# Loading x ahead of the first weight chunk, and a new order of calls, in a cross-attention kernel on eight cores

## The chip, the cores and the metric

The kernel runs on one Trainium2 chip, on all 8 NeuronCores at once. Each core works on two of the 16 batches and on its own copy of all weights; the cores do not talk to each other. On a core five engines run side by side, each with its own queue of instructions in program order: TensorE (PE), VectorE (DVE), ScalarE (ACT), GpSimd (POOL) and SyncE (SP, which issues most DMAs). They wait for each other by semaphores. The metric is the time on the device in microseconds of the slowest core.

## The reference

Two cross-attention modules share the query side x (256 rows of 512 features per batch). Module a reads `ctx_512`, module v reads `fside_BxSxS_0` (both 256 rows of 256 features). Their outputs and x are added, and a normalised linear layer with a residual follows:

```
x1n = ln(x) * g1 + b1;  x2n = ln(ctx) * g2 + b2          # per module
q = x1n @ Wq + bq;  k = x2n @ Wk + bk;  v = x2n @ Wv + bv
out_m = softmax(q @ k.T * scale) @ v @ Wo + bo
y = out_a + out_v + x
result = (ln(y) * g + b) @ fc_W + fc_b + y
```

## The kernel before, in words

All is in float32. Rows lie in tiles of 128: a core has four tiles of x (n = 0 to 3, two for each batch b) and four of each context. The query and key weights are joined first: M = Wq Wk^T of each module, so that the scores are z1 M z2^T with the normalised inputs z1 and z2. `joined_weights(m, e)` is the e-th quarter (a chunk of 128 of the 512 inner columns, 385 KB) of that product for module m: four matmuls into the four banks `prod`, as soon as that chunk of `qk` has been loaded. `turn_z1(b)` transposes the two normalised tiles of batch b on TensorE (eight transposes into the banks `turn`).

Around it, x of batch b goes this way: SP loads it (`load_x`, 512 KB), DVE computes mean and variance (`x_moments`), POOL the inverse deviation (`rstd_x`), DVE the normalised rows (`norm_x`), TensorE the transposes (`turn_z1`), and ACT and DVE split the result into a high and a low part (`hi_z1`, `lo_z1`), since the following products run as three passes in the faster fp32r form. The contexts go the same way: `load_ctx`, `ctx_moments`, `rstd_ctx`, `norm_ctx`, `turn_z2`, `evict_z2`. `project_batch` and `project` compute t = M^T z1^T; `scores(k)`, `exp`, `normalise`, `turn_probs`, `context` and `output` do the attention of pair k = 2m + b; `output_weights` joins Wv and Wo; `linear` is the last layer. Bias terms are collected on the side: ACT scales chunks (`bias_product`, `query_product`), POOL adds them up (`sum_bias_products`, `sum_products`), and `key_term` on TensorE needs the sums.

Nothing schedules at run time. The order of the calls at the end of each engine's block is written out by hand, and each call holds its own waits; an engine that waits holds back all calls behind it. Eleven matmuls on a tile of ones (`warm_up`) stand at the head of TensorE's queue. The loads leave SP in the order of its calls, all in one queue, with no wait ahead of the first twelve:

```
load_qk(0, 0)
load_x(0)
load_qk(0, 1)
```

`turn_z1(0)` waits for `z1_ready` of both tiles of batch 0; `joined_weights(m, e)` waits for `qk_loaded[m][e]`; `turn_z2(0)` waits for all four `z2_ready` of module 0; `key_term(0)` for three sums (`u_sums`). `turn_probs(k)` waits for `probs_ready` (by `normalise(k)` on ACT), `constant_row(0)` for `row_lo_done[0]` (POOL's `lo_row(0)`).

Of the kernel before, what the change touches and what calls it, by code (L numbers as in the profile page):

```python
# [32 lines left out]
def build(nc, a):  # L33
# [4 lines left out]
    DC, EC, D2C = D // P, E // P, D2 // P  # L38
# [20 lines left out]
    with ctx:  # L59
# [156 lines left out]
        def _(sp):  # L216
            def load_qk(m, e):
                sp.dma_start(qk[m][:, e, :], a[f"qk{m}"][e * P:(e + 1) * P, :]).then_inc(qk_loaded[m][e], 16)

            def load_x(b):  # L220
                sp.dma_start(x_in[:, b * T:(b + 1) * T, :].rearrange("p t d -> p (t d)"),
                             x_rows[b]).then_inc(x_loaded[b], 16)
# [19 lines left out]
            def store(n):  # L242
                b, t = divmod(n, T)
                for i, (_, cols) in enumerate(columns(n)):
                    sp.wait_ge(out_ready, n + i + 1)
                    sp.dma_start(out_rows[b, :, t * D + cols.start:t * D + cols.stop], y[:, n, cols]).then_inc(stored, 16)


            load_qk(0, 0)
            load_x(0)  # L250
            load_qk(0, 1)
            load_qk(0, 2)
            load_qk(0, 3)
# [10 lines left out]
            load_vo(1, 0)  # L264
            load_vo(1, 1)
            load_fc()
            for n in range(4):
                store(n)
            sp.wait_ge(stored, 16 * (TILES + 1))


# [1 line left out]
        def _(pe):  # L273
# [189 lines left out]

            warm_up()
            joined_weights(0, 0)
            joined_weights(0, 1)
            turn_z1(0)
            joined_weights(0, 2)
            joined_weights(0, 3)
            project_batch(0, 0)  # L470
# [9 lines left out]
            turn_z2(1)  # L480
            joined_weights(1, 3)
            scores(0)
            scores(1)
            project(2)
            project(3)
            key_term(1)
            row_terms()
            turn_z2(2)
            turn_z2(3)
            row_term_columns()  # L490
            output_weights(0)
            scores(2)
            scores(3)
            output_weights(1)
            turn_probs(0)
            turn_probs(1)
            output_weights(2)
            turn_probs(2)
            turn_probs(3)
            output_weights(3)  # L500
            context(0)
            context(2)
            context(1)
            context(3)
            constant_row(0)
            output(0)
            output(1)
            output(2)
            turn_y(0)
            output(3)  # L510
            constant_row(1)
            turn_y(1)
            linear(0)
            turn_y(2)
            linear(1)
            turn_y(3)
            linear(2)
# [4 lines left out]
        def _(act):  # L522
# [101 lines left out]
            load_vectors()  # L624
            bias_product(0, 0)
            bias_product(0, 1)
            for k in range(DC):
                hi_z1(0, k)
            bias_product(0, 2)
            hi_M(0, 0)  # L630
            hi_M(0, 1)
            hi_M(0, 2)
# [2 lines left out]
            query_product(0, 1)  # L635
            query_product(0, 2)
            query_product(0, 3)
            bias_product(0, 3)
            for k in range(DC):
                hi_z1(1, k)  # L640
            bias_product(1, 0)
            bias_product(1, 1)
            evict_t(0)
            evict_t(1)
            bias_product(1, 2)
            bias_product(1, 3)
            evict_z2(0)
            evict_z2(1)
            hi_M(1, 0)
# [3 lines left out]
            query_product(1, 0)  # L653
            query_product(1, 1)
            query_product(1, 2)
            query_product(1, 3)
            hi_fc(0)
            hi_fc(1)
            row_terms()
            evict_z2(2)  # L660
            evict_z2(3)
            exp(0)
            exp(1)
            hi_fc(2)
            hi_fc(3)
            normalise(0)
            normalise(1)
            hi_WA(0)
            exp(2)
            exp(3)  # L670
            evict_probs(0)
            evict_probs(1)
            hi_WA(1)
            normalise(2)
            normalise(3)
            evict_probs(2)
            evict_probs(3)
            hi_WA(2)
            hi_WA(3)
            hi_c(0)  # L680
            hi_c(1)
            hi_row(0)
            hi_c(2)
            hi_c(3)
            constant_row(0)
            hi_row(1)
            centre_y(0)
            hi_y(0)
            centre_y(1)
            hi_y(1)  # L690
            constant_row(1)
            centre_y(2)
            hi_y(2)
            centre_y(3)
            hi_y(3)
# [3 lines left out]
        def _(dve):  # L699
# [114 lines left out]
            def shift_row(i):  # L814

                k = WA_ORDER[i]
                m, j = divmod(k, D2C)
                dve.wait_ge(WA_full, i + 1)
# [45 lines left out]


            constants()
            scaled_gains()
            x_moments(0)
            norm_x(0)
            for k in range(DC):  # L870
                lo_z1(0, k)
# [6 lines left out]
            for k in range(DC):  # L878
# [8 lines left out]
            lo_M(1, 3)  # L887
            row_max(0)
            norm_ctx(1)
            row_max(1)  # L890
            output_row(0, 0)
            output_row(0, 1)
            output_row(0, 2)
            output_row(0, 3)
            key_term(1)
            evict_t(2)
            evict_t(3)
            row_terms()
            exp_biases(0)
            exp_biases(1)  # L900
            invert(0)
            invert(1)
            lo_fc(0)
            lo_WA(0)
            lo_fc(1)
            row_max(2)
            exp_biases(2)
            row_max(3)
            exp_biases(3)
            output_row(1, 0)  # L910
            invert(2)
            output_row(1, 1)
            invert(3)
            output_row(1, 2)
            output_row(1, 3)
            shift_row(0)
            lo_WA(1)
            shift_row(1)
            lo_fc(2)
            lo_fc(3)  # L920
            linear_row(0)
            linear_row(1)
            linear_row(2)
            linear_row(3)
            lo_WA(2)
            shift_row(2)
            lo_WA(3)
            shift_row(3)
            lo_c(0)
            lo_c(1)  # L930
            lo_c(2)
            lo_c(3)
            residual(0)
            y_moments(0)
            residual(1)
            y_moments(1)
            residual(2)
            lo_y(0)
            y_moments(2)
            residual(3)  # L940
            lo_y(1)
            y_moments(3)
            result(0)
            lo_y(2)
            result(1)
            lo_y(3)
            result(2)
            result(3)

# [2 lines left out]
        def _(pool):  # L952
# [72 lines left out]
            lo_row(0)  # L1025
            residual_row(0)
            residual_row(1)
            rstd_y(0)
            residual_row(2)
            lo_row(1)  # L1030
            rstd_y(1)
            residual_row(3)
            rstd_y(2)
            add_linear_row(0)
            rstd_y(3)
            for n in range(1, 4):
                add_linear_row(n)


# [29 lines left out]
```

## Time and profile before

| | |
|---|---|
| median of 3 runs | 100.14 us (99.98 to 100.38) |
| profiled execution | 100.22 us, of which the span of the slowest core (core 5) is 98.3 us |
| other cores | 97.5 to 98.3 us |
| busy on core 5 | PE 92.5 us (94%), DVE 59.3, ACT 41.6, POOL 29.8 |
| DMA | 10.62 MB, nearly all in the first 35 us |

The span runs from the first to the last instruction of a core; the rest of the time lies around it. Busy times of the engines overlap. TensorE's share says that the kernel is close to one long TensorE queue, so what matters in the rows is where TensorE waits, and for what. In the rows a matmul in float32 counts as two (each is done in two passes), and its duration reaches past the start of the next one, so the distance between starts tells more than the durations.

### The profile page before, as it was taken

What the parts mean: (1) busy time and instruction counts of PE and PEld (TensorE: products, weight loads), DVE (VectorE), ACT (ScalarE), POOL (GpSimd) and SP (SyncE); (2) the same over time, 40 slices, a digit from 0 to 9 for tenths busy, and PEclk for the clock granted to TensorE, in tenths of its full rate; (3) what the DMA queues carried; (4) which work ended last, traced back from release to release, by engine and by line L of the source; (5) the groups of instructions that cost most, each with busy time, mean ns of one, the idle gap of its engine ahead of it and who ended that gap; (6) DMA issues with size and microseconds to landing.
All of it is one profiled execution on the core that took longest, in us unless ns stands there. A gap on an engine that the chain in (4) does not pass through costs nothing.

```text
span 98.3 us, 1350 instructions; the slowest of 8 cores (97.5 to 98.3 us)
## 1 busy us (share of the span) xinstructions
PE 92.5 (94%) x452; PEld 73.0 (74%) x452; DVE 59.3 (60%) x128; ACT 41.6 (42%) x92; POOL 29.8 (30%) x44
## 2 busy tenths in 40 slices
PE   5993999998999999999999999999999999999990
PEld 5983688987978888765684646488878888788880
DVE  1006458595685899954329999996326656553331
ACT  5112259407088850047972996144532040642000
POOL 6001100496229192000000000001384993498000
DMA  0989989999999500000000000000000000011332
GB/s 16 299 210 324 283 262 306 331 380 299 301 348 298 208 1 0 0 7 0 0 0 0 0 0 0 0 0 0 7 0 0 0 0 0 0 54 56 113 122 92
DMA packets 4477, 10.62 MB, mean 108 GB/s; under 512 B 499, under 2 KB 755, under 8 KB 4470
## 3 DMA queue, kind: packets, MB, share of 16 engines
q1 hardware_dynamic: 4326, 10.51, 33.7%
q8 instruction: 4, 0.07, 0.3%
q10 hardware_dynamic: 144, 0.02, 0.1%
q14 instruction: 3, 0.02, 0.1%
HBM read 9.48 MB, written 1.05 MB: 107 GB/s over the span
## 4 chain that ended last, share of the span: by engine, by line
PE 79%; DVE 8%; DMA 7%; POOL 2%; issue 1%; ACT 0%; SPq 0%; POOLq 0%
PE prod L275 37%; PE turn L275 35%; DMA x_in<-in_x_dram 7%; DVE z1T L701 1%; DVE z L745 1%; DVE ctx_bn L737 1%; DVE x_bn L723 1%; PE turn L305 1%; PE turn L358 1%; POOL ctx_rstd L975 1%; DVE z L731 1%; PE prod L358 1%; PE prod L443 1%; PE prod L404 1%; PE turn L404 1%; PE turn L443 1%
## 5 line engine op out<-in xcount | busy, mean ns | idle before, releaser
L275 PE MATMUL prod<-qk 128*128 128x258 f32 x64 | 15.1, 384 | 1.5 <-DMA qk<-in_qk_dram 1.5
L275 PEld LDWEIGHTS prod<-qk 128*128 128x128 f32 x64 | 11.7, 190 | 3.3 <-DMA qk<-in_qk_dram 1.9
L275 PE MATMUL turn<-z1T,M 128*128 128x256 f32 (+1 forms) x72 | 12.3, 326 | 0.4 <-DVE z1T L701 0.4
L275 PEld LDWEIGHTS turn<-z1T,M 128*128 128x128 f32 x72 | 10.5, 188 | 1.8 <-issue 0.6
L954 POOL TENSOR_TENSOR row_parts<-c_row,row_parts 128x512 fp32r<-128x512 f32 x1 | 1.3, 1268 | 30.9 <-ACT row_parts L527 30.9
L957 POOL TENSOR_TENSOR u_prod<-u_prod 128x514 f32<-128x514 f32 x6 | 7.1, 1190 | 4.4 <-ACT u_prod L527 4.1
L275 PE MATMUL turn<-vo 128*128 128x512 f32 x16 | 7.3, 597 | 0.0
L527 ACT ACTIVATE z1T<-turn 128x256 fp32r<-128x256 f32 (+1 forms) x10 | 3.6, 433 | 8.4 <-PE turn L305 6.8
L275 PE MATMUL prod<-vo 128*128 128x512 f32 x16 | 7.2, 592 | 0.0
L527 ACT ACTIVATE u_prod<-qk 128x257 f32<-128x257 f32 x8 | 3.9, 522 | 6.0 <-DMA qk<-in_qk_dram 6.0
L275 PE MATMUL turn<-fc,M 128*128 128x512 f32 x24 | 6.1, 403 | 0.0
L795 DVE SCALAR_TENSOR_TENSOR c_row<-vo,c_row 128x512 f32<-128x512 f32 x8 | 6.0, 750 | 0.1
L275 PE MATMUL prod<-WA,z1T 128*128 128x512 f32 x24 | 6.0, 400 | 0.0
L701 DVE TENSOR_TENSOR z1T<-turn,z1T 128x256 fp32r<-128x256 f32 (+1 forms) x10 | 4.2, 472 | 3.0 <-ACT z1T L527 3.0
L275 PE MATMUL prod<-fc,M 128*128 128x256 f32 (+1 forms) x36 | 6.0, 320 | 0.0
L275 PE MATMUL turn<-WA,z1T 128*128 128x512 f32 x24 | 5.9, 395 | 0.0
L1008 POOL TENSOR_TENSOR x_in<-x_in,c_row 128x512 f32<-128x512 f32 x4 | 5.1, 1292 | 2.2 <-ACT c_row L527 2.2
L275 PE MATMUL turn<-ones 128*128 128x128 f32 x22 | 4.7, 404 | 1.1 <-DVE ones L856 1.1
L1013 POOL TENSOR_TENSOR z<-z,f_row 128x512 f32<-128x512 f32 x4 | 5.1, 1297 | 1.9 <-ACT f_row L527 1.9
L275 PEld LDWEIGHTS prod<-fc,M 128*128 128x128 f32 x36 | 5.1, 188 | 0.5
L275 PEld LDWEIGHTS turn<-WA,z1T 128*128 128x128 f32 x24 | 4.5, 188 | 1.1
L275 PEld LDWEIGHTS turn<-ones 128*128 128x128 f32 x22 | 4.5, 314 | 1.1 <-DVE ones L856 1.1
(119 smaller groups left out, 168.0 us busy)
## 6 DMA issues: line engine op xcount, KB each, us to landing
qk<-in_qk_dram SPq DMA_DIRECT2D x8, 385.0 KB, 10.5
vo<-in_vo_dram SPq DMA_DIRECT2D x4, 770.0 KB, 16.4
x_in<-in_x_dram SPq DMA_DIRECT2D x2, 512.0 KB, 8.5
fcW<-in_L_xattn_fc_W_dram SPq DMA_DIRECT2D x1, 1024.0 KB, 17.4
out_dram<-z SPq DMA_DIRECT2D x3, 256.0 KB, 2.1
z<-in_ctx_dram SPq DMA_DIRECT2D x1, 512.0 KB, 13.3
z<-in_fside_BxSxS_dram SPq DMA_DIRECT2D x1, 512.0 KB, 14.7
out_dram<-z SPq DMA_DIRECT2D x2, 128.0 KB, 1.7
```

The lines of the kernel that those rows point to most:

```text
L275: return nc.tensor.matmul(out, l, r, start=start, stop=stop)
L305: last = nc.tensor.transpose(z1T_banks[k][:, n * P:(n + 1) * P], z1[:, n, k * P:(k + 1) * P], ident[:])
L358: last = nc.tensor.transpose(z2T_banks[k][:, n * P:(n + 1) * P], z2[:, m, n, j * P:(j + 1) * P], ident[:])
L404: last = nc.tensor.transpose(s_banks[k][:, kt * S + t * P:kt * S + (t + 1) * P], probs[:, k, t, kt * P:(kt + 1) * P], ident[:])
L443: last = nc.tensor.transpose(y_banks[n][:, c * P:(c + 1) * P], yn[:, n, c * P:(c + 1) * P], ident[:])
L527: return nc.scalar.activation(out, in_, ACT.Identity if "bias" in kw else ACT.Copy, **kw)
L701: return nc.vector.tensor_tensor(out, in_, h.bitcast(F32), ALU.subtract)
L795: nc.vector.scalar_tensor_tensor(c_row[:], vo[m][:, e, KW:], vo[m][:, e, BV:BV + 1], c_row[:], ALU.mult, ALU.add).then_inc(c_parts, 1)
L954: return nc.gpsimd.tensor_tensor(out, in_, h.bitcast(F32), ALU.subtract)
L957: return nc.gpsimd.tensor_tensor(out, a, b, ALU.add)
L1008: nc.gpsimd.tensor_tensor(x_in[:, n, :], x_in[:, n, :], c_row[:], ALU.add).then_inc(res_ready, 1)
L1013: nc.gpsimd.tensor_tensor(y[:, n, :], y[:, n, :], f_row[:], ALU.add).then_inc(yf_ready, 1)
```

## The change

SP issues the load of x of batch 0 ahead of the first weight chunk, and TensorE does `turn_z1(0)` between chunks 0 and 1 instead of after chunk 1. Behind that, the calls of all four compute engines stand in a new order; no call is added or dropped, and none changes its work. One wait differs: `shift_row` on DVE waits for ACT's high part of the same bank instead of for TensorE alone. The names `store(0)` to `store(3)` are written out, which moves all later line numbers by 2 or more.

The diff, cut to the loads, TensorE's queue and the parts of DVE and POOL up to the middle:

```diff
+            load_x(0)
             load_qk(0, 0)
-            load_x(0)
             load_qk(0, 1)
...
             joined_weights(0, 0)
+            turn_z1(0)
             joined_weights(0, 1)
-            turn_z1(0)
             joined_weights(0, 2)
...
             scores(0)
+            turn_z2(2)
+            project(2)
+            row_terms()
+            project(3)
+            turn_z2(3)
+            key_term(1)
+            row_term_columns()
             scores(1)
-            project(2)
-            project(3)
-            key_term(1)
-            row_terms()
-            turn_z2(2)
-            turn_z2(3)
-            row_term_columns()
             output_weights(0)
+            output_weights(1)
             scores(2)
+            turn_probs(0)
+            output_weights(2)
             scores(3)
-            output_weights(1)
-            turn_probs(0)
             turn_probs(1)
-            output_weights(2)
+            output_weights(3)
             turn_probs(2)
-            turn_probs(3)
-            output_weights(3)
             context(0)
             context(2)
+            turn_probs(3)
             context(1)
...
             x_moments(1)
+            ctx_moments(0)
             norm_x(1)
-            for k in range(DC):
-                lo_z1(1, k)
-            ctx_moments(0)
+            lo_z1(1, 0)
+            lo_z1(1, 1)
+            lo_z1(1, 2)
+            lo_z1(1, 3)
+            norm_ctx(0)
             key_term(0)
-            norm_ctx(0)
             ctx_moments(1)
+            norm_ctx(1)
...
             rstd_x(0)
+            sum_bias_products(0)
             rstd_x(1)
-            sum_bias_products(0)
+            rstd_ctx(0)
             sum_products(0)
-            rstd_ctx(0)
+            rstd_ctx(1)
             sum_bias_products(1)
-            rstd_ctx(1)
             sum_products(1)
```

TensorE's queue from its head, before (`prod<-qk` is a chunk of `joined_weights`, four matmuls each; L305 are the transposes of `turn_z1`; `turn<-z1T,M` is `project_batch`):

```order
L275 MATMUL turn<-ones 128x128 x11
L275 MATMUL prod<-qk 128x258 x8
L305 MATMUL turn<-ident,z 128x128 x8
L275 MATMUL prod<-qk 128x258 x8
L275 MATMUL turn<-z1T,M 128x256 x24
```

The same place in the changed kernel (its lines are 2 higher):

```order
L277 MATMUL turn<-ones 128x128 x11
L277 MATMUL prod<-qk 128x258 x4
L307 MATMUL turn<-ident,z 128x128 x8
L277 MATMUL prod<-qk 128x258 x12
L277 MATMUL turn<-z1T,M 128x256 x24
```

The eight transposes now follow one chunk and stand ahead of three.

DVE from the moments of x of batch 1 on, before (`x_bn` and `x_mv` are `x_moments(1)`, L731 is `norm_x(1)`, L701 `lo_z1(1, ...)`, `ctx_bn` and `ctx_mv` `ctx_moments`, `u_col` `key_term(0)`, L745 `norm_ctx(0)`):

```order
L723 BN_STATS x_bn<-x_in 128x6 x2
L726 BN_AGGR x_mv<-x_bn 128x2 x2
L731 TENSOR_SCALAR z<-x_in,x_mv,x_rstd 128x512 x2
L701 TENSOR_TENSOR z1T<-turn,z1T 128x256 x4
L737 BN_STATS ctx_bn<-z 128x6 x4
L740 BN_AGGR ctx_mv<-ctx_bn 128x2 x4
L718 TENSOR_SCALAR u_col<-turn 128x2
L745 TENSOR_SCALAR z<-z,ctx_mv,ctx_rstd 128x256 x4
```

DVE at the same place after the change (lines 6 higher):

```order
L729 BN_STATS x_bn<-x_in 128x6 x2
L732 BN_AGGR x_mv<-x_bn 128x2 x2
L743 BN_STATS ctx_bn<-z 128x6 x4
L746 BN_AGGR ctx_mv<-ctx_bn 128x2 x4
L737 TENSOR_SCALAR z<-x_in,x_mv,x_rstd 128x512 x2
L707 TENSOR_TENSOR z1T<-turn,z1T 128x256 x4
L751 TENSOR_SCALAR z<-z,ctx_mv,ctx_rstd 128x256 x4
L724 TENSOR_SCALAR u_col<-turn 128x2
```

The six operations of `ctx_moments(0)`, with their wait for the load of the context, now stand ahead of `norm_x(1)`, and `norm_ctx(0)` stands ahead of `key_term(0)`.

POOL from `rstd_x(1)` on, before (`u_prod` and `u_part` are the sums, `ctx_ve` and `ctx_rstd` are `rstd_ctx`):

```order
L973 TENSOR_TENSOR x_ve<-x_mv,eps 128x2
L975 TENSOR_TENSOR x_rstd<-x_ve,minus_half 128x2
L957 TENSOR_TENSOR u_prod<-u_prod 128x514 x3
L957 TENSOR_TENSOR u_part<-u_prod 128x257
L973 TENSOR_TENSOR ctx_ve<-ctx_mv,eps 128x4
L975 TENSOR_TENSOR ctx_rstd<-ctx_ve,minus_half 128x4
```

POOL at the same place after the change (lines 10 higher):

```order
L967 TENSOR_TENSOR u_prod<-u_prod 128x514
L983 TENSOR_TENSOR x_ve<-x_mv,eps 128x2
L985 TENSOR_TENSOR x_rstd<-x_ve,minus_half 128x2
L983 TENSOR_TENSOR ctx_ve<-ctx_mv,eps 128x4
L985 TENSOR_TENSOR ctx_rstd<-ctx_ve,minus_half 128x4
L967 TENSOR_TENSOR u_prod<-u_prod 128x514 x2
L967 TENSOR_TENSOR u_part<-u_prod 128x257
```

One of the long sums moved ahead of `rstd_x(1)`, and `rstd_ctx(0)` moved ahead of the other three.

## Rows read from the trace of the kernel before

**Rows 1.** List of cores: span and mean granted TensorE clock.

```profile
core 5: 98.3 us, clock 1.000
```

**Rows 2.** TensorE's waits: who for whom, us in total, times, longest.

```profile
PE prod L275 <- DMA qk<-in_qk_dram: 1.5, 1, 1.5
...
PE turn L275 <- DVE z1T L701: 0.4, 1, 0.4
```

**Rows 3.** Timeline, core 5, TensorE: start, us, engine, line, operation, idle before.

```profile
8.95 2.01 PE L275 MATMUL prod<-qk 128*128 128x258 f32 x8 [1.48 <-DMA qk<-in_qk_dram]
...
12.21 3.65 PE L275 MATMUL prod<-qk 128*128 128x258 f32 x16
15.64 3.33 PE L275 MATMUL turn<-z1T,M 128*128 128x256 f32 x24
...
22.30 1.04 PE L305 MATMUL turn<-ident,z 128*128 128x128 f32 x8
...
26.97 1.99 PE L275 MATMUL prod<-qk 128*128 128x258 f32 x8
29.06 1.09 PE L358 MATMUL turn<-ident,z 128*128 128x128 f32 x8
```

**Rows 4.** Timeline, core 5: first use of chunk 0 and x; norm_x(0).

```profile
4.67 0.51 ACT L527 ACTIVATE u_prod<-qk 128x257 f32<-128x257 f32 x1 [2.22 <-DMA qk<-in_qk_dram]
...
7.65 1.29 DVE L723 BATCH_NORM_STATS2 x_bn<-x_in 128x6 f32<-128x512 f32 x2 [2.62 <-DMA x_in<-in_x_dram]
...
10.34 1.00 DVE L731 TENSOR_SCALAR z<-x_in,x_mv,x_rstd 128x512 f32<-128x512 f32 x2 [1.19 <-POOL x_rstd L975]
```

**Rows 5.** Timeline, core 0: first use of chunk 0 and x; transposes, chunk 2.

```profile
5.21 0.51 ACT L527 ACTIVATE u_prod<-qk 128x257 f32<-128x257 f32 x1 [2.77 <-DMA qk<-in_qk_dram]
...
7.00 1.29 DVE L723 BATCH_NORM_STATS2 x_bn<-x_in 128x6 f32<-128x512 f32 x2 [1.44 <-DMA x_in<-in_x_dram]
...
10.96 1.04 PE L305 MATMUL turn<-ident,z 128*128 128x128 f32 x8
...
11.84 3.65 PE L275 MATMUL prod<-qk 128*128 128x258 f32 x16
```

**Rows 6.** Timeline, core 5, DVE and POOL, 19 to 29 us.

```profile
19.46 2.54 DVE L731 TENSOR_SCALAR z<-x_in,x_mv,x_rstd 128x512 f32<-128x512 f32 x2 [1.16 <-POOL x_rstd L975]
...
24.47 1.40 DVE L737 BATCH_NORM_STATS2 ctx_bn<-z 128x6 f32<-128x256 f32 x4
...
27.62 1.38 DVE L745 TENSOR_SCALAR z<-z,ctx_mv,ctx_rstd 128x256 f32<-128x256 f32 x4 [0.32 <-POOL ctx_rstd L975]
...
19.39 3.75 POOL L957 TENSOR_TENSOR u_prod<-u_prod 128x514 f32<-128x514 f32 x3
...
26.29 0.20 POOL L973 TENSOR_TENSOR ctx_ve<-ctx_mv,eps 128x4 f32<-128x4 f32 x1 [2.43 <-DVE ctx_mv L740]
```

**Rows 7.** Core 1, load of ctx: issue on SP; us to landing (last).

```profile
5.12 0.62 SPq L225 DMA_DIRECT2D z<-in_ctx_dram  x1
...
z<-in_ctx_dram SPq DMA_DIRECT2D x1, 512.0 KB, 14.0
```

**Rows 8.** Core 5: ACT's normalise and hi_c(0); a context product in the chain.

```profile
57.07 1.71 ACT L527 ACTIVATE probs<-probs,exp_inv 128x256 f32<-128x256 f32 x4
...
65.44 0.60 ACT L527 ACTIVATE z1T<-turn 128x512 fp32r<-128x512 f32 x1 [1.04 <-PE turn L275]
...
67.13 1.73 PE turn L275 x8
```

**Rows 9.** Warm-up and chunk 0, cores 0 and 4: duration ns min/median/max, first and last start.

```profile
L275 PE MATMUL turn<-ones x22: 421/421/581, 1.1 to 5.7; 128*128 128x128 f32 x22
L275 PE MATMUL prod<-qk x8: 381/381/639, 5.9 to 7.7; 128*128 128x258 f32 x8
...
L275 PE MATMUL turn<-ones x22: 275/420/580, 1.1 to 4.9; 128*128 128x128 f32 x22
```

**Rows 10.** Stretch on core 5: busy by engine, PEclk, DMA share, GB/s.

```profile
1.05:2.00 0.95, 0.94 (x4) 0.95 (x5) 0.21 (x1) 0.83 (x1) 0.82 (x5) 1.00 0.00 0
```

More of the change, by code:

```diff
@@ L266, in _ @@
             load_fc()
-            for n in range(4):
-                store(n)
+            store(0)
+            store(1)
+            store(2)
+            store(3)
             sp.wait_ge(stored, 16 * (TILES + 1))
@@ L507, in _ @@
             output(1)
+            constant_row(1)
             output(2)
@@ L510, in _ @@
             output(3)
-            constant_row(1)
             turn_y(1)
+            turn_y(2)
             linear(0)
-            turn_y(2)
             linear(1)
@@ L626, in _ @@
             bias_product(0, 1)
-            for k in range(DC):
-                hi_z1(0, k)
+            hi_z1(0, 0)
             bias_product(0, 2)
+            hi_z1(0, 1)
+            hi_z1(0, 2)
+            bias_product(0, 3)
+            hi_z1(0, 3)
             hi_M(0, 0)
@@ L637, in _ @@
             query_product(0, 3)
-            bias_product(0, 3)
-            for k in range(DC):
-                hi_z1(1, k)
+            hi_z1(1, 0)
+            hi_z1(1, 1)
+            hi_z1(1, 2)
+            hi_z1(1, 3)
             bias_product(1, 0)
@@ L644, in _ @@
             evict_t(1)
-            bias_product(1, 2)
-            bias_product(1, 3)
             evict_z2(0)
@@ L655, in _ @@
             query_product(1, 2)
+            bias_product(1, 2)
+            evict_z2(2)
             query_product(1, 3)
+            bias_product(1, 3)
+            row_terms()
+            exp(0)
             hi_fc(0)
+            normalise(0)
+            hi_WA(0)
+            evict_z2(3)
+            hi_WA(1)
             hi_fc(1)
[L659 to L662, printed above, removed]
             exp(1)
-            hi_fc(2)
[L665 to L669, printed above, removed]
-            exp(3)
[L671 to L675, printed above, removed]
+            evict_probs(0)
+            normalise(1)
+            exp(2)
+            normalise(2)
+            evict_probs(1)
+            hi_WA(2)
+            hi_fc(2)
+            exp(3)
             evict_probs(2)
-            evict_probs(3)
-            hi_WA(2)
             hi_WA(3)
             hi_c(0)
+            normalise(3)
+            evict_probs(3)
+            hi_row(1)
+            hi_row(0)
             hi_c(1)
-            hi_row(0)
+            constant_row(0)
             hi_c(2)
+            hi_fc(3)
             hi_c(3)
-            constant_row(0)
-            hi_row(1)
             centre_y(0)
+            centre_y(1)
             hi_y(0)
-            centre_y(1)
+            centre_y(2)
+            constant_row(1)
             hi_y(1)
-            constant_row(1)
-            centre_y(2)
             hi_y(2)
@@ L817, in shift_row @@
                 m, j = divmod(k, D2C)
-                dve.wait_ge(WA_full, i + 1)
+                dve.wait_ge(WA_hi_done, i + 1)
                 dve.wait_ge(c_parts, 2 * EC + i)
@@ L866, in _ @@
             constants()
-            scaled_gains()
             x_moments(0)
             norm_x(0)
-            for k in range(DC):
-                lo_z1(0, k)
+            lo_z1(0, 0)
+            lo_z1(0, 1)
+            scaled_gains()
+            lo_z1(0, 2)
+            lo_z1(0, 3)
             lo_M(0, 0)
@@ L876, in _ @@
             x_moments(1)
+            ctx_moments(0)
             norm_x(1)
-            for k in range(DC):
-                lo_z1(1, k)
-            ctx_moments(0)
+            lo_z1(1, 0)
[3 more added lines that the diff above has]
+            norm_ctx(0)
             key_term(0)
-            norm_ctx(0)
             ctx_moments(1)
+            norm_ctx(1)
             lo_M(1, 0)
@@ L887, in _ @@
             lo_M(1, 3)
+            output_row(0, 0)
+            key_term(1)
             row_max(0)
-            norm_ctx(1)
-            row_max(1)
-            output_row(0, 0)
+            evict_t(2)
+            row_terms()
+            exp_biases(0)
+            invert(0)
             output_row(0, 1)
@@ L894, in _ @@
             output_row(0, 3)
-            key_term(1)
-            evict_t(2)
+            row_max(1)
+            lo_WA(0)
+            exp_biases(1)
             evict_t(3)
[L898 to L905, printed above, removed]
+            linear_row(0)
+            output_row(1, 0)
+            linear_row(1)
             row_max(2)
             exp_biases(2)
[L908 to L911, printed above, removed]
+            invert(1)
             output_row(1, 1)
-            invert(3)
             output_row(1, 2)
             output_row(1, 3)
+            lo_WA(1)
+            invert(2)
             shift_row(0)
-            lo_WA(1)
             shift_row(1)
[L919 to L922, printed above, removed]
             linear_row(2)
             linear_row(3)
+            row_max(3)
             lo_WA(2)
+            exp_biases(3)
+            lo_fc(0)
             shift_row(2)
+            invert(3)
+            lo_fc(1)
             lo_WA(3)
@@ L930, in _ @@
             lo_c(1)
+            lo_fc(2)
             lo_c(2)
             lo_c(3)
+            lo_fc(3)
             residual(0)
@@ L937, in _ @@
             residual(2)
+            y_moments(2)
             lo_y(0)
-            y_moments(2)
             residual(3)
             lo_y(1)
+            lo_y(2)
             y_moments(3)
+            lo_y(3)
             result(0)
-            lo_y(2)
             result(1)
-            lo_y(3)
             result(2)
@@ L1017, in _ @@
             rstd_x(0)
+            sum_bias_products(0)
             rstd_x(1)
-            sum_bias_products(0)
+            rstd_ctx(0)
             sum_products(0)
-            rstd_ctx(0)
+            rstd_ctx(1)
             sum_bias_products(1)
-            rstd_ctx(1)
             sum_products(1)
             lo_row(0)
+            lo_row(1)
             residual_row(0)
             residual_row(1)
+            residual_row(2)
+            residual_row(3)
+            add_linear_row(0)
+            add_linear_row(1)
             rstd_y(0)
-            residual_row(2)
-            lo_row(1)
             rstd_y(1)
-            residual_row(3)
             rstd_y(2)
-            add_linear_row(0)
+            add_linear_row(2)
+            add_linear_row(3)
             rstd_y(3)
-            for n in range(1, 4):
-                add_linear_row(n)
 def kernel(**inputs):
```

## The prediction, made before the changed kernel was run

> **What bounds the kernel now.** I read the list of cores first: all eight run within a per cent, and the slowest, core 5, takes 98.3 us [rows 1]. Then the waits: TensorE has hardly any: 1.5 us for a weight chunk, 0.4 us for z1T [rows 2]. So the kernel is one TensorE queue, and only a gap in that queue can be won or made. In its timeline [rows 3] I look for starts that come later than the work ahead of them explains. Two chunks of the weight product take 15.64 - 12.21 = 3.43 us, so one takes 1.72.
> - Front: chunk 1 starts only at 8.95, when it has landed, and the eight transposes of z1, for which z1 is ready at 10.34 + 1.00 = 11.35 [rows 4], bring the start of chunk 2 to 12.21. From that start to the end of the span it is 98.3 - 12.21 = 86.1 us, in which I look for further gaps.
> - At 28.7: chunk 2 of the second module starts at 26.97 and is done at 28.69; the transposes of z2 start at 29.06, right after norm_ctx(0) ends (27.62 + 1.38) [rows 3, 6]. That gap is 0.37 us, of which some 0.02 us is the ordinary hand-over: 0.35 us.
>
> **The front, step by step.** Loads of one queue land in the order of issue here: on core 5 chunk 0 (385 KB) is used from 4.67, x of batch 0 (512 KB) from 7.65, chunk 1 from 8.95 [rows 3, 4]. The change swaps the first two; the bytes of both together are the same, so I let chunk 0 land when x did, 7.65, and chunk 1 unchanged. x now comes alone in front: an estimate from the two landings is 4.67 + (512 - 385)/512 x (7.65 - 4.67) = 5.41. From landing to z1 it took 11.35 - 7.65 = 3.70 us, so z1 is ready at 9.11. TensorE: chunk 0 from 7.67 to 9.39, eight transposes 0.88 us (10.96 to 11.84 on core 0 [rows 5]), chunk 1 (there since 8.95) 1.72: chunk 2 starts at 11.99 instead of 12.21, a gain of 0.22. On core 0 the estimate makes x late rather than chunk 0 [rows 5]: 5.21 + 0.248 x (7.00 - 5.21) = 5.65, z1 at 9.35, chunk 2 at 9.39 + 0.88 + 1.72 = 11.99. Two cores by two paths come to 12.0; I take 0.22. The idle time does not go; it moves ahead of chunk 0, and what is late next is chunk 0 itself.
> Bounds: if x landed as early as a first load does (4.67), and chunk 0 in time, z1 is ready at 8.37 and chunk 2 starts at 10.99, 1.2 us sooner. If both loads advanced side by side and landed at 7.65, z1 would be ready at 11.35 and chunk 2 would start at 13.99, 1.8 us later. The order of landings in the rows stands against that.
> ACT's bias_product(0,3) and DVE's scaled_gains change places with hi_z1 and lo_z1; ACT and DVE wait there anyway until TensorE has done chunk 3, so I cost this at nothing.
>
> **The middle.** ctx_moments(0) now stands ahead of norm_x(1) on DVE, and rstd_ctx(0) ahead of the three long sums of sum_products(0) on POOL. What is queued behind the wait for ctx is norm_x(1), and TensorE waits for that. I work it out with the latest landing that I found, core 1's: 5.12 + 14.0 = 19.1 [rows 7]. The moments take 26.29 - 24.47 = 1.8 us until POOL starts on them, and rstd_ctx(0) another 27.62 - 26.29 = 1.3 [rows 6]: it is done at 22.2, not at 27.6. norm_x(1) runs from 20.9 to 21.9, as it takes 1.00 us where POOL is idle [rows 4]; TensorE comes to it at 22.30 - 0.22 = 22.1 on core 5 [rows 3]. norm_ctx(0) follows lo_z1(1), whose end is at 24.47 less the 0.22, and takes 1.38: it is done at 25.7 against a need at 28.5. So the 0.35 us goes whole. The sums on POOL, two long and one short, take less than the 3.75 us of three long ones [rows 6] and end before 26.0; the two small matmuls of key_term(0), which stand ahead of the row at 26.97 and take some 0.4 us, need them at 26.4. norm_x(1) had run beside the sums and needed 2.54 us there [rows 6]; in the new order these come later.
> At one place a rule speaks against this. By the rows a normalising operation of DVE beside POOL's sums took 1.27 us instead of 0.50; beside small POOL operations none is shown, so the price of rstd_ctx(0) beside norm_x(1) lies between 0 and all of its own 1.3 us. I take 0.2, nearer to the nothing, since the long sums are not there: 22.1, just in time. The Trainium skill (SBUF — State Buffer, "SBUF: two separate sides") says that VectorE and GpSimd share a port pair as an exclusive lock, held for the whole instruction; that would make it the full 1.3 us, which is priced as a rival below.
>
> **Later calls.** The waits name no later gap of TensorE as long as these two [rows 2], so the new order can win little there and can lose. I checked each new neighbour for cover. evict_z2(3) now waits on ACT behind hi_WA(0), but the whole of output_weights(1) covers it before scores(2). The narrowest is turn_probs(3): after context(0) ACT does hi_c(0) (0.60) and two pieces of normalise(3) (1.71 for four, so 0.86), together 1.5 us beside context(2), which takes 1.73 [rows 8]; 0.2 us remains, and the price if it fails is about as small. lo_row(0) behind evict_probs(3) and two hi_row has about as much. The five stores come closer together, but the last still waits for the last half of linear(3). I take 0 for all this, with 0 to 0.6 as bounds.
>
> **Sum.** 98.3 - 0.22 - 0.35 = 97.73 us of span. The profiled execution took 100.22, 1.92 around the span: 99.65. It lies 0.08 above the median of 100.14, so 99.6 us.
>
> **Rivals.**
> - The clock comes too late (slower). Each core warms TensorE up with eleven matmuls, 22 records. On core 0 they start at 1.1 to 5.7, 0.22 us apart, all with the long duration of 421 ns; on core 4 the last ones are shorter (275 ns) and start 0.11 us apart, the last at 4.9, 0.8 us sooner; so some seven are short, from 4.1 on. On core 0 one record of chunk 0, which starts at 5.9, still has 639 ns against 381 for the others [rows 9]. That is the 1.2 and the 2.4 GHz level, though the granted clock column says 1.00 already at 1.05 to 2.00 [rows 10]. So the clock rose between about 4.1 and 6.2 us, on core 0 only while chunk 0 was already running. In the new order TensorE is idle from 5.9 until 7.0 to 7.65. Where the clock has not risen by the end of the warm-up, it may rise only after new work: that took 3.0 to 5.1 us from the start of work in these rows. At half speed for that long, 1.5 to 2.6 us are lost on such a core, and one of eight is enough: 99.6 + 1.5 = 101.1, up to 102.2. Against it: on core 5 a gap of 1.5 us ahead of chunk 1 left the clock high. The Trainium skill (TensorE: Matmul & The Clock Gate, "What's actually happening") has it that the throttled state is the default and activity releases it; by that the new gap is a risk exactly here.
> - x lands late (no change). If the first load does not gain by going first, z1 and not chunk 0 sets the transposes: x at 5.9 puts chunk 2 at 12.25, nothing is won in front, and only the 0.35 us remains: 99.8 to 100.2. The change then does not do what it says. The scatter of the first landing (4.67 and 5.21 on two cores) speaks for it.
> - ctx holds up norm_x(1) (no change). With the full 1.3 us beside it, norm_x(1) ends at 23.2 on core 1, 1.1 us after TensorE needs it there, part of it hidden since core 1 is not the slowest; 0.6 of it lost makes 100.2. It decides where ctx lands after some 19.3 or the port costs the whole instruction.
> - Both loads come sooner than I let them: up to the 1.2 us above, 98.7 to 99.1.
>
> **Chances.** Forecast 0.58 (its own range 99.3 to 100.0), clock 0.15, x late 0.14, ctx 0.06, sooner 0.07. A run of this kernel can tell about 0.5% (0.5 us) from no change. The forecast lies at that edge, so it gives 0.36 to faster, 0.20 to the same and 0.02 to slower (a wait that I missed); with the sooner case faster is 0.43, with the two cases of no change the same is 0.40, and with the clock slower is 0.17. The range of 99.0 to 101.0 leaves out the upper half of the clock case and the best of the sooner one.
>
> **What would show it.** Right: x_bn starts near 5.4 and chunk 0 near 7.0 to 7.7; transposes start without a gap after chunk 0; chunk 2 starts near 12.0 on the slowest core; the start of the z2 transposes is 1.72 us after that of the chunk ahead, not 2.09; no wait of TensorE after that. Wrong: records of chunk 0 at twice their duration, a wait of TensorE on z1 longer than 0.2 us, or a span that runs on for other than 85.7 us after the start of chunk 2.

## The result, and the profile after

The changed kernel is slower: 102.69 us (median of 4 runs, 102.23 to 103.03) against 100.26 us for the kernel before beside it. The ratio is 1.024, with an interval of 1.021 to 1.027. The prediction said 99.6 us, 99.0 to 101.0. (In some executions, of any of these kernels, two or more neighbouring cores run at a lower clock to the end; the comparisons leave these out, and where few others were left no ratio is given.)

The list of cores of the profiled execution (102.42 us) answers to [rows 1]: span and mean granted clock.

```profile
core 0: 97.4 us, clock 1.000
core 1: 99.9 us, clock 0.983
core 2: 100.6 us, clock 0.983
core 3: 97.2 us, clock 0.999
core 4: 96.9 us, clock 0.996
core 5: 100.0 us, clock 0.983
core 6: 98.7 us, clock 1.000
core 7: 97.9 us, clock 0.999
```

Before, the cores lay within 0.8 us of each other. Now cores 0, 3 and 4 are shorter than any core before, and cores 1, 2 and 5 are longer by some 2 us and share a clock of 0.983. The slowest core sets the time, so the question is what happened on core 2. (In two of the other three executions the slowest core, at 101.2 us, has a clock of 1.000 in this list. They have no profile of their own; core 2 of `r1_front_only` below shows how that can be.) Its TensorE timeline, columns as in [rows 3]:

```profile
1.06 4.64 PE L277 MATMUL turn<-ones 128*128 128x128 f32 x22 [1.06 <-DVE ones L862]
8.62 3.63 PE L277 MATMUL prod<-qk 128*128 128x258 f32 x8 [2.93 <-DMA qk<-in_qk_dram]
12.09 1.04 PE L307 MATMUL turn<-ident,z 128*128 128x128 f32 x8
12.96 5.39 PE L277 MATMUL prod<-qk 128*128 128x258 f32 x24
18.13 3.35 PE L277 MATMUL turn<-z1T,M 128*128 128x256 f32 x24
...
29.49 1.99 PE L277 MATMUL prod<-qk 128*128 128x258 f32 x8
31.32 1.04 PE L360 MATMUL turn<-ident,z 128*128 128x128 f32 x8
```

TensorE's waits on this core, as in [rows 2]:

```profile
PE prod L277 <- DMA qk<-in_qk_dram: 2.9, 1, 2.9
...
PE turn L277 <- DVE z1T L707: 0.4, 1, 0.4
```

The wait for a chunk has grown from 1.5 to 2.9 us and stands elsewhere: TensorE idles for 2.93 us between the warm-up and chunk 0, which lands at 8.61 (its first use by ScalarE) instead of the 7.65 that I assumed. Then chunk 0 takes 12.09 - 8.62 = 3.47 us from start to start. On core 3, which landed it at 6.54, the same chunk took 1.84:

```profile
6.56 2.01 PE L277 MATMUL prod<-qk 128*128 128x258 f32 x8 [0.96 <-DMA qk<-in_qk_dram]
8.40 1.04 PE L307 MATMUL turn<-ident,z 128*128 128x128 f32 x8
```

Stretches of one microsecond on core 2, with TensorE's busy share, its count of records, and the granted clock behind it (the last two columns are DMA), answer to [rows 10]:

```profile
5.00:6.00 1.00, 0.70 (x6) 1.00 0.83 187
...
7.00:8.00 1.00, 0.00 (x0) 1.00 1.01 305
8.00:9.00 1.00, 0.38 (x1) 0.76 0.98 327
9.00:10.00 1.00, 1.00 (x3) 0.50 1.08 287
10.00:11.00 1.00, 1.00 (x4) 0.50 0.90 273
11.00:12.00 1.00, 1.00 (x4) 0.53 0.99 246
12.00:13.00 1.00, 1.00 (x11) 1.00 0.91 216
```

The clock falls to the 1.2 GHz level just as chunk 0 arrives, and is back at 2.4 GHz when chunk 0 is over. It had risen before: the warm-up's shortest records here are 274 ns against 421 for most of them, as on core 4 of [rows 9]. On cores 1 and 5 the clock fell only after chunk 0 had begun there (at 7.92 and 8.08): it is 0.83 between 8 and 9 us on core 1, and 0.69 between 9 and 10 us on core 5. The loss is the same: from the start of chunk 0 to that of `project_batch` it takes 9.57, 9.51 and 9.56 us on cores 1, 2 and 5, and 7.88 on core 0, where the clock stayed up.

**Where the 2.3 us of core 2 went.** The start of `project_batch` was at 15.64 on the slowest core before [rows 3] and is at 18.13 now, 2.49 later. Of that, 3.47 - 1.84 = 1.63 is the half clock under chunk 0; the remaining 0.86 is the late start of the front, since chunk 0 at 8.62 with the clock up would have given 16.50. From there to the end it was 98.3 - 15.64 = 82.66 and is 100.6 - 18.13 = 82.47: the later calls gained 0.19.

### The profile page after: what moved, and what is told of

Read it like the earlier page. It is cut to its first block, busy times and chain, and to the rows that moved or that the text cites. A ratio compares the mean times of both kernels' runs of the same rounds, so it can differ in the third digit from the quotient of the medians.

```text
span 100.6 us, 1350 instructions; the slowest of 8 cores (96.9 to 100.6 us)
## 1 busy us (share of the span) xinstructions
PE 93.5 (93%) x452; PEld 74.4 (74%) x452; DVE 54.8 (54%) x128; ACT 42.0 (42%) x92; POOL 30.8 (31%) x44
## 4 chain that ended last, share of the span: by engine, by line
PE 88%; DMA 7%; DVE 1%; ACT 0%; SPq 0%; issue 0%
PE prod L277 44%; PE turn L277 37%; DMA qk<-in_qk_dram 7%; PE turn L307 1%; PE prod L406 1%; PE turn L406 1%; PE prod L445 1%; PE turn L445 1%; PE prod L360 1%; PE turn L360 1%; DVE z L858 0%; DVE z1T L707 0%; ACT z1T L529 0%; SPq L221 0%; PE prod L349 0%
## 5 line engine op out<-in xcount | busy, mean ns | idle before, releaser
L277 PE MATMUL prod<-qk 128*128 128x258 f32 x64 | 16.6, 414 | 2.9 <-DMA qk<-in_qk_dram 2.9
L277 PEld LDWEIGHTS prod<-qk 128*128 128x128 f32 x64 | 12.9, 208 | 5.0 <-DMA qk<-in_qk_dram 3.1
L529 ACT ACTIVATE z2T<-z,y_mv 128x512 f32<-128x512 f32 x4 | 2.9, 725 | 6.7 <-DVE y_mv L847 6.7
L277 PEld LDWEIGHTS prod<-vo 128*128 128x128 f32 x16 | 3.0, 189 | 3.4 <-issue 3.4
```

Of the source, the lines that this page charges most:

```text
L277: return nc.tensor.matmul(out, l, r, start=start, stop=stop)
L529: return nc.scalar.activation(out, in_, ACT.Identity if "bias" in kw else ACT.Copy, **kw)
```

## The experiments

Theory at this point: the clock costs some 1.7 us, the late landing of chunk 0 the rest, and the later calls gain. Rivals: the later calls cost part of it, or the longer wait holds something back beside the clock.

### Front alone, order alone

`r1_front_only` is the kernel before with the front of the change; `r2_order_only` is the changed kernel with the front undone.

```diff
 r1_front_only against before
+            load_x(0)
             load_qk(0, 0)
-            load_x(0)
...
             joined_weights(0, 0)
+            turn_z1(0)
             joined_weights(0, 1)
-            turn_z1(0)
```

> The kernel before with nothing but the front of the change: x of batch 0 loaded first, its transposes between chunks 0 and 1. Clock theory (TensorE sits idle between warm-up and chunk 0, on some cores the clock falls to half for about 3.4 us, 1.7 us lost there): 102.5 to 103.1 us, rows of cores 1, 2 and 5 at clock 0.98. Late-load theory (chunk 0 lands up to 1 us later on some cores, and that alone costs): 101 to 101.5, clock 1.0 on all. Order theory (the calls moved later cost the 2.4 us): 100.0 to 100.3.

Measured: 103.68 us (median of four, 102.82 to 104.35) against 100.56, ratio 1.031 (1.026 to 1.037). The front by itself makes the whole loss and a little more. The kernel before loses the clock at times, too: in 8 of its 75 executions beside the runs of this section one or two cores have a clock of 0.979 to 0.983, and the time is 101.8 to 102.8 us; the 100.56 leaves these out. They were not profiled; the gap ahead of chunk 1, up to 2.04 us (core 3) in the profile of the kernel before, is the likely place.

In the profile of `r1_front_only` only core 1 has a clock of 0.983, but the slowest is core 2, with a clock column of 1.00 throughout. Its row, and one stretch inside it, with core 6 behind:

```profile
8.42 3.81 PE L275 MATMUL prod<-qk 128*128 128x258 f32 x8 [2.31 <-DMA qk<-in_qk_dram]
```

```profile
9.00:10.00 1.00, 1.00 (x4) 1.00 1.15 339
```

```profile
8.36 2.01 PE L275 MATMUL prod<-qk 128*128 128x258 f32 x8 [2.25 <-DMA qk<-in_qk_dram]
```

Chunk 0 is slow on core 2 too, though the column shows 1.00: this core's warm-up had no short record (22 of them, none below 421 ns), so its clock had not risen when the gap came. That is the case that the prediction's rival described. It does not follow in every case: five other cores of this run had no short record in the warm-up either, and took chunk 0 at the short duration after gaps of 0.46 to 2.25 us, core 6 after the longest. The duration of the records tells the level here, not the column.

The second kernel has the diff of the change without these lines.

> The changed kernel with the front undone: chunk 0 loaded first, transposes after chunk 1, every other call in the new order. Clock theory and late-load theory: the 0.35 us gap ahead of the z2 transposes is gone, some 0.1 us is lost on the stores that come closer together, so 99.9 to 100.1 us against 100.26. Order theory: 102 or more.

Only two of its executions count, 100.27 and 101.99 us beside 100.56: no verdict. In the second, cores 0 and 6 have a clock of 0.981 and 0.982, a loss of the clock with the old front, as the kernel before has it. The profile (100.27) has no core at a lower clock, and so speaks against a loss from the order. It was run again below.

### The changed kernel with a longer warm-up

```diff
-        WARM_UP = 11
+        WARM_UP = 20
```

> The changed kernel with 20 matmuls of warm-up instead of 11, so that TensorE works until about 7.7 us, when chunk 0 has landed on most cores. Clock theory: the clock stays up on all cores, 1.7 us come back on the slowest; what remains is the late landing of chunk 0 on some cores: 100.0 to 100.9. Late-load theory: unchanged, 102.2 to 102.8. Order theory: unchanged.

Measured: 101.23 us, ratio 1.005 (1.003 to 1.008), all clocks at 0.996 to 1.000. Keeping TensorE at work up to chunk 0 gives 1.8 percentage points of the 2.4 back. What is left, 0.5 us, had two readings: the warm-up itself now ends after chunk 0 has landed on some cores, or chunk 0 lands late on others. A warm-up of 15 tells them apart.

> The changed kernel with 15 warm-up matmuls for 11. With 20 the clock stayed up, but on several cores the warm-up ended only after chunk 0 had landed, so part of the 0.5 us that stayed above before may be the longer warm-up itself. Theory of the warm-up's length: with 15 the warm-up ends near 6 to 7 us, chunk 0 is taken as it lands, gaps stay under 2 us: 0.1 to 0.3 us less than with 20, that is 0.2 to 0.4 above before. Theory of the late landing (chunk 0 lands at 8.0 to 8.7 on some core whatever the warm-up): as with 20, 0.5 above before. Should gaps of 2 us and more remain on the cores that land last, the clock falls there again in part of the runs: 1 to 2.5 us above before.

Measured: 100.77 us, ratio 1.006 (1.004 to 1.008): as with 20, so it is the landing. In its profile the span of a core follows the landing of its chunk 0: 5.99 on core 0, 8.41 on core 1. List of cores, and core 1's TensorE:

```profile
core 0: 97.0 us, clock 1.000
core 1: 98.7 us, clock 1.000
```

```profile
8.43 2.01 PE L277 MATMUL prod<-qk 128*128 128x258 f32 x8 [1.68 <-DMA qk<-in_qk_dram]
...
16.32 3.35 PE L277 MATMUL turn<-z1T,M 128*128 128x256 f32 x24
```

Core 0 is 1.3 us ahead of the slowest core before [rows 1], core 1 is 0.4 behind it, and the time is core 1's. The gap of 1.68 us on core 1 left the clock up.

### The gap alone

The loads stay as before; only chunk 0 on TensorE also waits for x, so that the gap of the change stands in the kernel before, without its loads. In the second run the warm-up is 20 long.

```diff
+                if m == 0 and e == 0:
+                    pe.wait_ge(x_loaded[0], 16)
```

> The kernel before, with one wait more: chunk 0 on TensorE also waits for x of batch 0, which lands behind it. Order of loads, transposes after chunk 1 and all other calls as before. The gap of 1.5 us then stands ahead of chunk 0 instead of behind it; by the sum the third chunk starts no later (chunk 0 at 7.1 to 7.7, done by 9.4, z1 ready at 11.35 as before). Clock theory: the clock falls or rises late on some core, 101.3 to 102.2. Late-load and order theories: no change, 100.1 to 100.5.

Measured: 101.81 to 102.22 us (three executions) beside 100.56. Cores 1, 4 and 7 have a clock of 0.983. Core 4, TensorE and one stretch inside the chunks, and core 2's chunks:

```profile
1.06 4.66 PE L275 MATMUL turn<-ones 128*128 128x128 f32 x22 [1.06 <-DVE ones L858]
8.22 5.41 PE L275 MATMUL prod<-qk 128*128 128x258 f32 x16 [2.50 <-DMA x_in<-in_x_dram]
```

```profile
10.00:11.00 1.00, 1.00 (x3) 0.50 0.89 290
```

```profile
7.22 5.35 PE L275 MATMUL prod<-qk 128*128 128x258 f32 x16 [1.10 <-DMA x_in<-in_x_dram]
```

Two chunks take 5.41 on core 4 instead of the 3.65 of this form. Core 2 pays as much after a gap of only 1.10 us: its warm-up had no short record, and its clock column says 1.00. Three other cores without a short record (0, 5 and 6) took the two chunks in 3.72 to 3.79 after gaps of 1.20 to 2.09 us.

> r4_gap_only (loads as before, chunk 0 on TensorE also waits for x of batch 0) with 20 warm-up matmuls for 11. Clock theory: the wait cost its 1.5 to 1.7 us only through the clock, so with TensorE kept at work until the wait ends no core shows a clock of 0.983; chunks 0 and 1 then end at 7.65 + 3.5 = 11.2 for before's 11.0 or so and chunk 2 starts 0.2 to 0.3 us later on the core that lands last: 0 to 0.4 us more than before. Rival (the wait itself holds back something of the front, as the weights' joining or buffers): still 1 us or more above before.

Measured: 100.81 us, ratio 1.006 (1.004 to 1.008). No core is below 0.996. The same wait costs 1.5 us (102.05 against 100.56) with the short warm-up and 0.6 with the long one, and the 0.6, more than the 0.4 that I allowed, is a later start: on core 3, the slowest with 99.0, the long warm-up held chunk 0 back until 8.50, and the two chunks then ran at full clock.

```profile
1.05 7.61 PE L275 MATMUL turn<-ones 128*128 128x128 f32 x40 [1.05 <-DVE ones L858]
8.50 3.65 PE L275 MATMUL prod<-qk 128*128 128x258 f32 x16
```

So the wait holds nothing else back; the gap costs by the clock.

### The later calls

`r7_order_again` is `r2_order_only` once more; `r5_middle_only` takes only the calls around the second transposes into the kernel before:

```diff
 DVE
+            ctx_moments(0)
             norm_x(1)
...
-            ctx_moments(0)
-            key_term(0)
             norm_ctx(0)
+            key_term(0)
 POOL
-            rstd_x(1)
             sum_bias_products(0)
-            sum_products(0)
+            rstd_x(1)
             rstd_ctx(0)
+            sum_products(0)
 ACT
+            bias_product(0, 3)
             hi_M(0, 0)
...
-            bias_product(0, 3)
```

> The kernel before, with only the calls around the second key block in the new order: norm_x(1) behind ctx_moments(0) and ahead of key_term(0) but behind norm_ctx(0) on VectorE, rstd_ctx(0) ahead of rstd_x(1) and sum_products(0) on GpSimd, bias_product(0,3) ahead of hi_M(0,0) on ScalarE. Theory of the middle: the 0.4 us that TensorE waited for z1T ahead of the second transposes goes, as it did in the changed kernel, and nothing else changes: 0.3 to 0.4 us less than before, ratio 0.996 to 0.997. Rival (the gain is taken back behind, as by a bunching of the stores): within 0.15 us of before. Clocks 1.00 on all cores in either case, since the start is the one before.

> The same kernel as r2_order_only, whose runs were mostly disturbed: the changed kernel with loads and transposes at the front as in the kernel before. Theory: 0.35 us of the middle gained less 0.14 at the end: 0.1 to 0.4 us less than before. Rival (the later calls carry part of the loss of 2.4 us): 0.5 us or more above before. If r5_middle_only gains more than this one, the calls behind the second key block give part of it back.

Measured: middle alone 99.92 us, ratio 0.998 (0.9948 to 1.0004); all later calls 99.98 us, 0.997 (0.995 to 0.999). The new order is a gain of 0.2 to 0.3 us, all of which the middle can account for, though its own interval just reaches no change; the two cannot be told apart, so the calls behind it cost and bring nothing that shows. `r7_order_again` is the one version here whose interval lies below the kernel before. (One execution of the middle alone, 101.78 us, has a core at 0.981, as the kernel before has at times.) The second transposes in `r7_order_again`, core 2, against the start 2.09 after the chunk's in [rows 3]:

```profile
26.41 1.99 PE L277 MATMUL prod<-qk 128*128 128x258 f32 x8
28.24 1.04 PE L360 MATMUL turn<-ident,z 128*128 128x128 f32 x8
```

They start 1.83 after the chunk, and 1.82 after it in `r5_middle_only` (core 2). Behind them nothing changed: to the end of the span it was 98.3 - 29.06 = 69.24 and is 97.5 - 28.24 = 69.26.

### What spreads the landings

x loaded first landed between 4.24 and 6.60 us on the eight cores after the change, one core early and one late in each of the pairs (0,1), (2,3), (4,5), (6,7); chunk 0 as first load before spread only from 3.80 to 5.21. Two runs bear on that. In the first, x is loaded third, behind chunks 0 and 1.

```diff
             load_qk(0, 0)
-            load_x(0)
             load_qk(0, 1)
+            load_x(0)
```

> The kernel before with x of batch 0 loaded third, behind weight chunks 0 and 1. Looked at: over the eight cores, the spread of the first, second and third landing. Theory of the rows (x's load with its own row shape is what lands unevenly over neighbouring cores): chunk 0 spreads 1.2 to 1.5 us as in the kernel before, chunk 1 1 us or less, x the widest. Theory of the size (the first 512 KB of whatever kind land unevenly, and the spread shrinks with what has been moved since): chunks 0 and 1 together, 512 KB as x alone has, spread 1.8 us or more at chunk 1. Time: x lands near 8.9 us in place of 7.65, so the transposes and what hangs on them start about 1.2 us later where they are on the path: 0.5 to 1.5 us above before by either.

The spreads were 1.40 us for chunk 0, 1.20 for chunk 1 and 1.14 for x, so neither theory holds as I wrote it: the second load is not as wide as the size theory wants, nor x the widest. The time I missed by far: 104.12 us in its one execution. TensorE ran both chunks, and then waited for z1. Core 6, the slowest (102.3), and a stretch of it:

```profile
5.34 3.65 PE L275 MATMUL prod<-qk 128*128 128x258 f32 x16
12.10 2.12 PE L305 MATMUL turn<-ident,z 128*128 128x128 f32 x8 [3.12 <-DVE z L731]
14.02 5.79 PE L275 MATMUL prod<-qk 128*128 128x258 f32 x16
```

```profile
15.00:16.00 1.00, 1.00 (x4) 0.50 1.05 322
```

It is the same loss: a gap of 3.12 us, and then two chunks in 5.79 for 3.65. Five cores show a clock of 0.983 or less. I had costed this gap, too, at its length alone.

In the second, x comes in two transfers of 256 KB, with rows of 2 KB for 4 (and 20 warm-up matmuls):

```diff
+                if b == 0:
+                    for t in range(T):
+                        sp.dma_start(x_in[:, t, :], x_rows[0][:, t * D:(t + 1) * D]).then_inc(x_loaded[0], 16)
+                    return
...
-                dve.wait_ge(x_loaded[b], 16)
+                dve.wait_ge(x_loaded[b], 16 if b else 32)
```

> The changed kernel with 20 warm-up matmuls and x of batch 0 loaded as two transfers of 256 KB (rows of 2 KB for rows of 4 KB). Looked at: the landing of all of x and of chunk 0 on the eight cores; with one transfer x landed between 4.24 and 6.60 us, early on one core of each pair (0,1), (2,3), (4,5), (6,7) and late on the other. Theory of the row length (long rows of one core go ahead of its neighbour's): the spread falls to 1.4 us or less. Theory that the pair's bandwidth is handed to one core after the other whatever the rows: spread 2 us or more, again one early and one late core in each pair. Time: near that of the changed kernel with 20 warm-up matmuls in either case, 101.0 us, if chunk 0 lands as late as there.

x landed between 4.65 and 5.97 us, a spread of 1.32, and chunk 0 between 7.61 and 8.09, a spread of 0.48 against 2.14 after the change. The latest x, on core 6, first use by DVE and, of chunk 0, by ACT:

```profile
5.97 1.29 DVE L733 BATCH_NORM_STATS2 x_bn<-x_in 128x6 f32<-128x512 f32 x2 [4.71 <-DMA x_in<-in_x_dram]
...
8.09 0.51 ACT L533 ACTIVATE u_prod<-qk 128x257 f32<-128x257 f32 x1 [5.65 <-DMA qk<-in_qk_dram]
```

In the four profiles with one transfer (the changed kernel, `r1_front_only`, `r3_after_warm20`, `r9_after_warm15`) x spread over 1.88 to 2.62 us and chunk 0 over 1.83 to 2.42. That speaks for the length of the rows, but the edit also makes two transfers of one, which was not tried apart; pairs still had an early and a late core (4.65 on core 2, 5.74 on core 3), and it is one execution. The time, 100.76 us in that execution, is no better: chunk 0 is now late on all cores alike.

### The better order with a somewhat longer warm-up

`r7_order_again` with 14 warm-up matmuls for 11, run twice:

> The later calls of the changed kernel, loads and transposes at the front as before (r7_order_again), and 14 warm-up matmuls for 11. The kernel before itself shows a core at 0.981 in 2 of its 29 executions beside r7, each time with about 101.8 us: it has a gap ahead of chunk 1 that is near the point where the clock falls. Theory: a warm-up that ends near 6.0 to 6.5 us pushes chunk 0 to 6.5 to 8.3 or so, still ahead of or near chunk 1's landing (8.1 to 9.1), closes most of that gap and costs nothing: the median as r7, 99.7 to 100.1, ratio 0.995 to 0.998, and no execution with a clock near 0.98. Rival: the longer warm-up pushes chunk 0 past chunk 1's landing on the slowest core, 0.2 to 0.5 us more than r7.

> The same kernel as r11_order_warm14, in whose executions whole dies ran at a lower clock, so that no ratio came out. Same theories: the median as r7, ratio to before 0.995 to 0.998, and no execution with one core near 0.98; or 0.2 to 0.5 us more than r7 if the longer warm-up pushes chunk 0 past chunk 1's landing on the slowest core.

Only one of the twelve executions counts, with 99.61 us and all clocks at 1.000. One is too few: whether the longer warm-up is worth anything, or costs something, stays open.

## Why the prediction was wrong, point by point

- **What bounds the kernel** was read rightly. From the second transposes to the end, spans differ by 0.02 us between kernels; all that changed lies ahead of them, in two gaps of the TensorE queue and in the clock behind the first. On core 2 the span is 2.87 us above the forecast's 97.73. Of this 1.63 is the half clock, which the sum put at nothing; 1.08 the front, a loss of 0.86 for a gain of 0.22; 0.09 the middle; and 0.07 is left.
- **The front: the step that failed first.** It set chunk 0's landing to 7.65, "the bytes of both together are the same", from core 5, with core 0 beside it. Before, the second of the two loads landed between 6.79 and 7.65 us on the eight cores; after the change it lands between 6.47 and 8.61, and the time is that of the latest core. (The second path of the prediction, core 0, was no support for a gain: chunk 2 at 11.99 there is later than the 11.84 of [rows 5].) With the other steps of the sum, chunk 0 at 8.61 moves chunk 2 from 11.99 to 12.95, 0.74 later than before instead of 0.22 sooner. A second term was short: a chunk that follows a gap takes 1.84 from start to start, not 1.72. Both together make a loss of 0.86 where a gain of 0.22 stood. `r9_after_warm15` shows it with the clock up: +0.6 us, net of the gain in the middle. Where chunk 0 lands at 7.61, as on core 0 of `r10_x_halves`, chunk 2 starts at 15.52 - 3.43 = 12.09, a gain of 0.12; the working was right for its landing, but not every core has that landing.
- **x too late**: it was, but not on the core that sets the time. The prediction's 5.41 to 5.65 was near the middle of 4.24 to 6.60. On core 2, with x at 6.41, the transposes followed chunk 0 without a wait, since chunk 0 was late and slow. On core 6, with x at 6.60 and the clock up, they waited for z, and from chunk 0 to `project_batch` it took 8.60 us for the 7.88 of core 0:

```profile
7.72 2.01 PE L277 MATMUL prod<-qk 128*128 128x258 f32 x8 [1.74 <-DMA qk<-in_qk_dram]
9.97 1.34 PE L307 MATMUL turn<-ident,z 128*128 128x128 f32 x8 [0.24 <-DVE z L737]
```

- **The clock: the larger part of the miss.** It was priced rightly, given too small a chance (0.15), and so left out of the sum. The price was 1.5 to 2.6 us; the runs gave 1.8 (ratios of 1.024, and of 1.006 with a warm-up of 15), and the rows 1.63 on the slowest core. Two things were misjudged. I let the clock be lost only where it had not risen by the end of the warm-up. That case exists (core 2 of `r1_front_only`), but on cores 1, 2 and 5 here it had risen, and fell behind gaps of 1.97 to 2.93 us (on core 5 no record of the warm-up is short, but the first ones of chunk 0 are, at 381 ns). And I took core 5's gap of 1.5 us before as evidence against, while the new gap reaches 2.93 on the core that lands last: the same wrong landing made the gap look short. With eight cores and a maximum over them, a loss that needs one core is likely. The Trainium skill (TensorE: Matmul & The Clock Gate, "What's actually happening") has the throttled state as the default that activity releases; the stretches of core 2, 1.00 in the warm-up and 0.50 after idling, agree.
- **The middle** was right in place and too large in size: 0.35 predicted, 2.09 - 1.83 = 0.26 measured. The prediction measured the gap against 1.72, but a chunk at this place takes 1.83 by itself; no wait of TensorE is left there.
- **The port.** I allowed `rstd_ctx(0)` 0.2 us on `norm_x(1)`, with the Trainium skill's exclusive lock (SBUF — State Buffer, "SBUF: two separate sides") as the price of a rival. On core 2, VectorE and GpSimd:

```profile
20.71 1.37 DVE L743 BATCH_NORM_STATS2 ctx_bn<-z 128x6 f32<-128x256 f32 x4
...
22.28 0.97 DVE L737 TENSOR_SCALAR z<-x_in,x_mv,x_rstd 128x512 f32<-128x512 f32 x2
...
22.50 0.35 POOL L983 TENSOR_TENSOR ctx_ve<-ctx_mv,eps 128x4 f32<-128x4 f32 x1 [0.58 <-DVE ctx_mv L746]
22.93 1.18 POOL L985 TENSOR_TENSOR ctx_rstd<-ctx_ve,minus_half 128x4 f32<-128x4 f32 x1
```

  `norm_x(1)` took 0.97 us with both of GpSimd's operations beside it, and 1.00 with GpSimd idle [rows 4]: VectorE paid nothing. It had started first (22.28 against 22.50), so the rows do not show what GpSimd ahead of it would have cost. GpSimd paid a little: 0.35 for `ctx_ve` against 0.20 alone [rows 6], and 1.18 for `ctx_rstd` against the 1.02 that it took before.
- **Later calls** at nothing: right, 69.24 and 69.26 us behind the second transposes.

## What to carry to other kernels

A load that moves ahead of the first work lengthens the idle time behind the warm-up, and TensorE can then pay, beside the late start, for the half clock after the gap: compare the longest gap on any core, not on one core alone, with gaps that are known to have kept the clock, and stretch the warm-up where it is longer. That a gap is short is no guarantee: where the warm-up had not raised the clock, 1.10 us was enough (core 2 of `r4_gap_only`). A landing is a spread over cores and the slowest sets the time, so put the latest of eight into the sum, and take the spread of the load that will stand first from rows of its own shape. Take the parts of a change apart: here the part that gained 0.3 us was hidden behind one that lost more than 2.5.

## What was not expected of the hardware

- The clock falls again after it has risen. In the changed kernel gaps of 1.97, 2.16 and 2.93 us lost it and gaps of 0.96 to 1.74 did not. The length alone doesn't decide: before, a gap of 2.04 us ahead of chunk 1 on core 3 left chunk 1 at its 2.01 us, and so did one of 2.25 us ahead of chunk 0 on core 6 of `r1_front_only`. What decides is open.
- The clock column can read 1.00 while matmuls run at the lower level, on cores whose clock had not risen yet (core 2 of `r1_front_only`, 636 ns records).
- A first load of 512 KB landed 2.2 us apart on neighbouring cores that ran the same program (4.24 and 6.41 on cores 3 and 2), and chunk 0 behind it 2.1 us apart. Two transfers with rows of 2 KB brought that to 1.3 and 0.5 us in one execution; the cause is open.
